# A rebuilt order of work in the front, and the second chunk's expert units on VectorE alone, in an eight-core audio layer kernel

## The chip, the cores and the metric

One Trainium2 chip, 8 cores. Each core computes one sequence of the batch of 8 and nothing is exchanged. The time is that of the slowest core on the device, in microseconds (us), the median of the runs.

## The reference, cut to what matters

Three blocks in a row on `x` of 8 x 750 x 128 in fp32: a convolution block with a feed-forward part and a max pooling over 3 tokens (748 tokens are left), a linear attention with decay, and a mixture of experts. `LN` is a layer norm without parameters.

```
h = silu(conv1(x)); h = silu(conv3(h)); y = LN(expand(h) + x) * g + b
z = LN(w_ff2(gelu(w_ff1(y))) + y) * g + b;   h = maxpool3(z)

n = LN(h); q, k = elu(...) + 1;  v;  decay = cumsum(log(0.9 + 0.1 sigmoid(...)))
h = h + rmsnorm(out_w @ (num / den))        # causal, 8 heads of 16

f = LN(LN(h)) * g + b
group = argmax of 2; top 2 of its 4 experts by softmax -> comb (tokens x 8)
hid = silu(a) * b of f @ expert_in          # one hidden layer for all experts
h = h + shared(f) + sum over e of comb[:, e] * (hid @ expert_out[e].T) + biases
```

The last line is the work of the tail: for each tile of 128 tokens, eight products of 128 columns, each scaled per token and added.

## The kernel before, in words

The 748 tokens are cut into two chunks, c = 0 (382 tokens) and c = 1 (366), each of three tiles of 128. Each chunk goes through the 40 steps named in `STEPS`, from `compress` over `conv`, `ln1`, `y`, `ff1`, `ln2`, `z`, `pool`, `ln3`, `hn`, `v`, `qk`, `ktm`, `cum`, then the attention tile by tile (`s` scores, `n` numerators, `t` turning them back), `at`, `out`, `res`, `f`, `gate`, `h0` to `h3`, `shared`, `cnt`, to the expert units `e0` to `e5`. Below, a step with a prime (ln2') is that of chunk 1.

Each of the four engines TensorE (PE), ScalarE (ACT), VectorE (DVE) and GpSimd (POOL) runs a program of its own, and the order in which it takes the steps of both chunks is a string in `ORDERS`: 0 is the next step of chunk 0, 1 that of chunk 1, w the next piece of the preparation of weights. `walk` follows the string. Engines wait for each other on counting semaphores, so an instruction waits for its input and for all that stands ahead of it in its engine's queue.

`FILLS` says how many matmuls of 128 x 256 on the tile `busy` TensorE runs ahead of a step (`keep_busy`, line 355). They compute nothing; they keep TensorE active while it would wait. There are 130 of them.

The weight preparation: `fold` on TensorE centres two weight matrices, VectorE copies them back (`folded`), writes bias rows for the matmuls (`elu_biases`, `split_biases`, lines 866 to 893), and in 8 pieces rounds weights to a high part `w_hi` (line 901), of which GpSimd makes the rest `w_lo` (line 306). A layer norm is: TensorE product on centred weights, squares on ScalarE (line 692), the power -1/2 on GpSimd (line 315), the product on VectorE (`normalise`, line 913).

An expert unit is half a tile's experts: six matmuls of 512 columns on TensorE (lines 669 to 671) into one bank of PSUM. Unit n of tile j = n // 2 uses bank n % 2. Even units are scaled and added by VectorE, four products of 128 columns, alternately into `held` and `acc` (line 1107). Odd units are scaled by ScalarE (line 811) and added by GpSimd in four additions (lines 335 to 341), which end with the tile's `chunk_done`; the last unit of chunk 1 is VectorE's too and ends with an addition (line 1114). SyncE then stores the six tiles in order, chunk 0 first (line 287).

Of the kernel before, what the change touches and what calls it, by code (L numbers as in the profile page):

```python
# [17 lines left out]
ALU = mybir.AluOpType  # L18
# [4 lines left out]
POOL = 3  # L23
# [34 lines left out]
def _layout():  # L58
    at = 0
    for name, width in [  # L60
# [31 lines left out]
ORDERS = dict(  # L92
    PE="00011000100110100010100100010110001010001111101010011001101000111101101110101111",
    ACT="00011000110010100001000110010101000101011101100100101101011000110111111010110111",
    DVE="1010000w010110w0010011000w010w10100100w010ww1w010110111011010100100110101111010111011101",
    POOL="0010001001000w11111011101101ww101001ww0110w0100w0011w01001000100011011100001111011001111",
)
# [4 lines left out]
FILLS = [  # L102
    dict(compress=14, conv=3, ln1=3, ff1=3, ln2=3, z=18, hn=4, v=1, ktm=7, out=5, gate=1, cnt=3, e0=2, e1=5, e2=1, e3=1),
    dict(conv=2, ln1=3, ff1=4, ln2=12, z=3, pool=6, cum=1, s0=6, out=5, f=6, gate=6, h0=1, e4=1),
]
FREE_BANK = dict(compress=2, conv=1, ln1=0, y=0, ff1=1, ln2=3, z=0, pool=0, ln3=1, hn=2, v=3, qk=3, ktm=1, cum=2, s0=3,
                 t1=3, t2=3, at=3, out=3, f=2, gate=2, h0=2, h1=1, cnt=1, e0=1, e1=2, e2=2, e3=2, e4=2, e5=2)
# [18 lines left out]
def build(nc, wpack, wsplit, brow, bexp, x, out):  # L126
    with ExitStack() as ctx:
# [111 lines left out]
        def keeps_state(c, j):  # L239

            return c == 0 or j < TILES - 1

        def on_dve(c, n):

            return n % 2 == 0 or (c == 1 and n == 2 * TILES - 1)

# [45 lines left out]
        def _(pool):  # L292
            TT = nc.gpsimd.tensor_tensor
            nc.gpsimd.memset(brow_s[:, :], 0.0).then_inc(padded, 1)
            nc.gpsimd.memset(bexp_s[:, :], 0.0).then_inc(padded, 1)
            nc.gpsimd.memset(elu_s[:, :], 0.0).then_inc(padded, 1)
            nc.gpsimd.memset(minus1[:, :], -1.0).then_inc(padded, 1)
            nc.gpsimd.memset(cnt9[0][:, :, :], 0.0).then_inc(padded, 1)
            nc.gpsimd.memset(cnt9[1][:, :, :], 0.0).then_inc(padded, 1)
            pool.wait_ge(made, MADE - 2)  # L300
# [47 lines left out]
        def _(pe):  # L348
# [7 lines left out]

            def fold():

                for n, name in enumerate(("expand_in", "ff2_in")):
                    last = mm(PS[0:HALF + 1, BANKS - 1, n * D:(n + 1) * D], w(name), w("center", 0, D), start=True,  # L360
                              stop=True)
                last = nc.tensor.transpose(PS[0:4, BANKS - 1, 2 * D:3 * D], twice[:, :], w("ident"))
                last.then_inc(folded_pe, 1)

            pe.wait_ge(busy_ready, 2)
# [3 lines left out]
            def steps(c):  # L369
# [44 lines left out]

                if c == 0:
                    pe.wait_ge(w_next, 16)
                    pe.wait_ge(made, MADE)
                    fold()
                pe.wait_ge(pads, PADS)
                if c:  # L420
                    residual(xs[c], c, 2)
                pe.wait_ge(s["h1_ready"], 2 - c)
# [6 lines left out]
                last.then_inc(s["pe_conv"], 1)  # L429
                if c == 0:  # L430
                    residual(xs[c], c, 2)
                yield "conv"
# [222 lines left out]
                for n in range(2 * TILES):  # L655

                    j, half = n // 2, n % 2
                    keep_busy(c, f"e{n}")
                    if n == 0:
                        pe.wait_ge(s["low_ready"], 2)  # L660
                    if n >= 2 and on_dve(c, n - 2):
                        pe.wait_ge(s["acc"], dve_sums(c, n - 2))
                    elif n >= 2:
                        pe.wait_ge(s["prod_ready"], act_products(c, n - 2))
                    dst = PS[:, B + half, :]
                    for hh in range(2):
                        cols = hh * EXP * D + half * BANK, hh * EXP * D + (half + 1) * BANK
                        hi, lo = h_hi[c][hh][:, tile(j)], h_lo[c][hh][:, tile(j)]
                        mm(dst, hi, part("expert_out", 0, *cols), start=hh == 0, stop=False)  # L669
                        mm(dst, hi, part("expert_out", 1, *cols), start=False, stop=False)  # L670
                        last = mm(dst, lo, part("expert_out", 0, *cols), start=False, stop=hh == 1)  # L671
                    last.then_inc(s["pe_exp"], 1)
                    yield f"e{n}"

            walk("PE", steps)


        @block.scalar
        def _(act):
# [5 lines left out]
            def steps(c):  # L685
# [134 lines left out]
        def _(dve):  # L820
# [15 lines left out]
            MS(h1[1][HALF:D, FRONT[1]:FRONT[1] + 1], 0.0).then_inc(pads, 1)  # L836
            MS(xs[1][:, FRONT[1] + 1:WIDE + 1], 0.0).then_inc(pads, 1)
            for c in range(2):
                MS(h2[c][HALF:HALF + 1, :], 1.0).then_inc(pads, 1)
                MS(g[c][HALF:HALF + 1, :], 1.0).then_inc(pads, 1)  # L840
                MS(h[c][:, POOLED[c]:WIDE], 0.0).then_inc(pads, 1)
                MS(vd[c][:, :, :, HE:HP], 0.0).then_inc(pads, 1)
            MS(h2[1][0:HALF, FRONT[1]:WIDE], 0.0).then_inc(pads, 1)
            V.memset(second[:, :], -1.0).then_inc(b_split, 1)
            V.memset(ones2_f[:, :], 1.0)
            dve.wait_ge(b_split, 1)
            dve.wait_ge(padded, 6)
            V.memset(second[0:EXP + 1, 0:1], 0.0)
            V.memset(second[0:1, 1:2], 0.0)
            for n in range(2):  # L850
                one = n * (EXP + 1) + EXP
                for c in range(2):
                    last = V.memset(cnt9[c][:, :, one:one + 1], 1.0)
            last.then_inc(b_split, 1)
            dve.wait_ge(w_first, 16)
# [4 lines left out]
            V.tensor_scalar(w("center", 0, D), w("ident"), 1.0 / D, None, ALU.subtract).then_inc(made, 1)  # L860
            dve.wait_ge(folded_pe, 1)
            lo = WCOLS["expand"][0]
            V.tensor_copy(W[0:HALF + 1, lo:lo + 2 * NC1].rearrange("p (a n) -> p a n", a=2)[:, :, 0:D],
                          PS[0:HALF + 1, BANKS - 1, 0:2 * D].rearrange("p (a n) -> p a n", a=2)).then_inc(folded, 1)

            def elu_biases():

                dve.wait_ge(padded, 6)
                V.tensor_scalar_add(elu_s[0:4, :], PS[0:4, BANKS - 1, 2 * D:3 * D], 1.0).then_inc(padded, 1)
                V.tensor_tensor(pick[:, 0:2], w("ident", 0, 2), w("ident", 2, 4), ALU.add)  # L870
# [23 lines left out]

            def weights():
                elu_biases()
# [10 lines left out]
            def steps(c):  # L907
# [190 lines left out]
                for n in range(2 * TILES):  # L1098
                    j, half = n // 2, n % 2
                    if on_dve(c, n):  # L1100
                        dve.wait_ge(s["pe_exp"], n + 1)
                        for e in range(EG):
                            src = PS[:, CB * c + half, e * D:(e + 1) * D]
# [3 lines left out]
                            V.scalar_tensor_tensor(dst, src, comb[c][:, j, half, e:e + 1], dst, ALU.mult,  # L1107
                                                   ALU.add).then_inc(s["acc"], 1)
                            done += 1
                    if c == 1 and n == 2 * TILES - 1:  # L1110

                        dve.wait_ge(s["acc"], done)
                        dve.wait_ge(s["chunk_done"], TILES - 1)
                        V.tensor_tensor(held[c][:, j, :], held[c][:, j, :], acc[c][:, j, :],
                                        ALU.add).then_inc(s["chunk_done"], 1)
                    yield f"e{n}"
# [91 lines left out]
```

## Time and profile before

| | us |
|---|---|
| median of 3 runs | 105.63 (105.59 to 105.86) |
| the profiled execution's own time | 105.87 |
| its span, first to last instruction, slowest core (core 5) | 103.7 |
| spans of the 8 cores | 102.4 to 103.7 |
| TensorE busy | 95.3 (92%) |
| VectorE, ScalarE, GpSimd busy | 63.1, 47.2, 35.2 |

The profile is of one execution. Busy TensorE includes the fills. Times within the span count from its start; the 2.2 us between span and own time lie around it. TensorE's ends are modelled, so starts are the safer numbers. In the chain of waits each row begins where the one before it released it.

### The profile page before, as it was taken

To read this page: it belongs to the slowest core of one execution; us is meant where nothing else is said; L and a number is where in the kernel's file an instruction comes from. 1 tells how busy PE (TensorE), PEld (TensorE's weight loads), DVE (VectorE), ACT (ScalarE), POOL (GpSimd) and SP (SyncE) were. 2 spreads that over 40 slices of the span, in tenths; PEclk is the share of its full clock that TensorE was granted. 3 is DMA by queue.
4 is the path that set the end of the run, shared out by engine and by line. 5 is a ranking of instruction groups with operands and counts; after the bars stand their busy time and mean duration, and the time that the engine had idled before them with its cause. 6 is when DMAs were issued, how large, how long until landed. Compare 5 with 4: busy or idle time off the path is not lost.

```text
span 103.7 us, 1850 instructions; the slowest of 8 cores (102.4 to 103.7 us)
## 1 busy us (share of the span) xinstructions
PE 95.3 (92%) x667; PEld 77.5 (75%) x667; DVE 63.1 (61%) x208; ACT 47.2 (46%) x138; POOL 35.2 (34%) x54
## 2 busy tenths in 40 slices
PE   1999998999979999999969899999999999999960
PEld 1946757978968864879934489999899998878730
DVE  5731049785226879488769953994774399270471
ACT  4023547704948356474230147474139954417400
POOL 7100020430630019303771211333213095706970
PEclk9999999999999999999999999999999999999999
DMA  2979910000000000000000000000000000000011
GB/s 45 263 180 298 303 57 9 0 0 0 0 0 3 6 0 0 0 0 0 6 0 0 0 0 6 0 0 0 0 3 0 0 6 25 0 25 0 0 50 47
DMA packets 1749, 3.46 MB, mean 33 GB/s; under 512 B 205, under 2 KB 1483, under 8 KB 1613
## 3 DMA queue, kind: packets, MB, share of 16 engines
q1 hardware_dynamic: 1597, 3.25, 12.0%
q10 hardware_dynamic: 144, 0.11, 0.3%
q8 instruction: 5, 0.08, 0.3%
q14 instruction: 3, 0.02, 0.1%
HBM read 2.97 MB, written 0.38 MB: 32 GB/s over the span
## 4 chain that ended last, share of the span: by engine, by line
PE 83%; ACT 7%; DVE 7%; issue 1%
PE PS L355 14%; PE PS L530 6%; PE PS L669 5%; PE PS L671 5%; PE PS L670 5%; PE PS L624 3%; PE PS L551 3%; PE PS L625 3%; PE PS L629 3%; PE PS L643 3%; PE PS L496 2%; PE PS L376 2%; PE PS L387 2%; PE PS L570 2%; PE PS L393 2%; PE PS L409 2%
## 5 line engine op out<-in xcount | busy, mean ns | idle before, releaser
L355 PE MATMUL PS<-busy 128*128 128x256 f32 x130 | 24.2, 317 | 2.2 <-DVE busy L824 2.2
L355 PEld LDWEIGHTS PS<-busy 128*128 128x128 f32 x130 | 19.2, 207 | 4.4 <-DVE busy L824 2.2
L315 POOL TENSOR_TENSOR rstd<-var,weights 128x3 f32<-128x3 f32 x6 | 5.3, 891 | 30.0 <-ACT squares L692 30.0
L306 POOL TENSOR_TENSOR w_lo<-split_staged,w_hi 128x384 fp32r<-128x384 f32 x8 | 8.0, 1007 | 7.0 <-DVE w_hi L901 7.0
L811 ACT ACTIVATE scores<-PS,comb 128x128 f32<-128x128 f32 x20 | 5.7, 370 | 8.9 <-PE PS L671 8.9
L913 DVE TENSOR_TENSOR normed<-PS,rstd 128x384 f32<-128x384 f32 x6 | 3.3, 556 | 10.4 <-POOL rstd L315 10.4
L669 PE MATMUL PS<-w_hi,h_hi 128*128 128x512 f32 x24 | 9.5, 396 | 0.0
L671 PE MATMUL PS<-w_hi,h_lo 128*128 128x512 f32 x24 | 9.5, 395 | 0.0
L670 PE MATMUL PS<-w_lo,h_hi 128*128 128x512 f32 x24 | 9.5, 394 | 0.0
L530 PE MATMUL PS<-q_own,k 64*128 64x512 f32 x24 | 8.2, 639 | 1.2 <-DVE scores L980 1.2
L1107 DVE SCALAR_TENSOR_TENSOR held<-PS,comb,held 128x128 f32<-128x128 f32 x14 | 4.9, 347 | 7.3 <-PE PS L671 7.3
L980 DVE TENSOR_TENSOR scores<-PS,weights 128x512 f32<-128x512 f32 x12 | 7.7, 683 | 0.9 <-PE PS L530 0.9
L692 ACT ACTIVATE squares<-PS 128x130 f32<-128x130 f32 x18 | 4.8, 274 | 4.1 <-PE PS L393 2.1
L759 ACT ACTIVATE num<-PS 128x256 f32<-128x256 f32 x6 | 2.3, 378 | 7.5 <-PE PS L551 7.5
L624 PE MATMUL PS<-f_hi,w_hi 128*128 128x384 f32 x16 | 5.6, 349 | 0.0
L335 POOL TENSOR_TENSOR scores<-scores 128x256 f32<-128x256 f32 x5 | 3.7, 738 | 5.0 <-ACT scores L811 5.0
L625 PE MATMUL PS<-f_hi,w_lo 128*128 128x384 f32 x16 | 5.4, 336 | 0.0
L671 PEld LDWEIGHTS PS<-w_hi,h_lo 128*128 128x128 f32 x24 | 4.5, 187 | 1.1
L530 PEld LDWEIGHTS PS<-q_own,k 64*128 64x128 f32 x24 | 2.8, 184 | 3.3 <-issue 2.6
L669 PEld LDWEIGHTS PS<-w_hi,h_hi 128*128 128x128 f32 x24 | 4.5, 188 | 1.0 <-ACT scores L811 0.2
L670 PEld LDWEIGHTS PS<-w_lo,h_hi 128*128 128x128 f32 x24 | 4.5, 188 | 0.8
L1107 DVE SCALAR_TENSOR_TENSOR acc_odd<-PS,comb,acc_odd 128x128 f32<-128x128 f32 x14 | 4.8, 343 | 0.0
(202 smaller groups left out, 222.8 us busy)
## 6 DMA issues: line engine op xcount, KB each, us to landing
split_staged<-wsplit SPq DMA_DIRECT2D x1, 1536.0 KB, 10.4
weights<-wpack SPq DMA_DIRECT2D x1, 705.0 KB, 8.1
out<-held SPq DMA_DIRECT2D x4, 64.0 KB
x<-x_cm SPq DMA_DIRECT2D x1, 192.5 KB, 3.0
x<-x_cm SPq DMA_DIRECT2D x1, 183.5 KB, 3.4
weights<-wpack SPq DMA_DIRECT2D x1, 161.0 KB, 3.4
weights<-wpack ACTq DMA_DIRECT2D x1, 104.0 KB, 3.2
out<-held SPq DMA_DIRECT2D x1, 63.0 KB
```

The costliest lines, as they stand in the source:

```text
L306: TT(w_lo[:, cols], staged[:, cols], w_hi[:, cols].bitcast(F32), ALU.subtract).then_inc(w_low, 1)
L315: TT(rstd[c][:, :], var[c][:, :], w("halfneg"), ALU.pow).then_inc(s["rstd_ready"], 1)
L355: mm(PS[:, CB * c + FREE_BANK[name], 0:BUSY], busy[:, 0:D], busy[:, :], start=True, stop=True)
L530: mm(PS[:, B + 2 + r, :].rearrange("p (a n) -> p a n", a=GH), k[c][rows, tile(j)], q_own[c][rows, :, tile(j)], start=True, stop=True, tile ...
L624: mm(dst, part(name, 0, lo, hi), f_hi[c][:, :], start=True, stop=False)
L625: mm(dst, part(name, 1, lo, hi), f_hi[c][:, :], start=False, stop=False)
L669: mm(dst, hi, part("expert_out", 0, *cols), start=hh == 0, stop=False)
L670: mm(dst, hi, part("expert_out", 1, *cols), start=False, stop=False)
L671: last = mm(dst, lo, part("expert_out", 0, *cols), start=False, stop=hh == 1)
L811: last = A(prod[c][k % 2][:, e, :], bank(c, 1, e * D, (e + 1) * D), ACT.Identity, scale=comb[c][:, j, 1, e:e + 1])
L980: V.tensor_tensor(sm[c][j % 2][:, b, :, :], src, causal, ALU.mult).then_inc(s["masked"], 1)
L1107: V.scalar_tensor_tensor(dst, src, comb[c][:, j, half, e:e + 1], dst, ALU.mult, ALU.add).then_inc(s["acc"], 1)
```

## The change

It gives each engine a new order of steps and TensorE new fills (141 for 130, among them 23 ahead of f, 18 ahead of y' and z' each, 8 ahead of e5'). With the orders expanded, TensorE's new front reads: compress, conv, fold, compress', ln1, conv', y, ln1', ff1, ln2, y', z, ff1', pool, ln2', ln3, z', hn, pool', v, qk, ln3', ktm, cum, s0, s1, hn', n0, s2, n1, v', qk', t0, n2, t1, ktm', t2, cum', at, s0', out, s1', res, n0', s2', n1', t0', f, gate. Before, it read: compress, conv with the fold in it, ln1, compress', conv', y, ff1, ln2, ln1', z, pool, y', ff1', ln3, ln2', hn, v, qk, z', ktm, pool', cum, s0, ln3', s1, n0, s2, hn', n1, v', qk', t0, n2, t1, ktm', t2, cum', at, out, res, s0', s1', n0', s2', n1', f, t0', gate. The tail read shared', cnt', e0', e4, e1', e5, e2', e3', e4', e5' and now reads shared', cnt', e0', e1', e4, e2', e3', e5, e4', e5'.

Six other edits: the residual of chunk 0 comes ahead of its convolution as chunk 1's did; the fold is a weight step of TensorE, and the copy of its result, the elu rows and the bias rows are three weight steps of VectorE; six memsets go from VectorE to GpSimd, and GpSimd's memsets wait for the fill tile; ScalarE loads the exponential table after ln3 for chunk 0 only; all units of chunk 1 are VectorE's (`ON_POOL`), which adds `acc` to `held` after each tile; and the last unit of chunk 1 is computed in two halves of 256 columns in two banks, with `acc` added to `held` first and then four products one after the other into `held`.

```diff
 FILLS = [
-    dict(compress=14, conv=3, ln1=3, ff1=3, ln2=3, z=18, hn=4, v=1, ktm=7, out=5, gate=1, cnt=3, e0=2, e1=5, e2=1, e3=1),
-    dict(conv=2, ln1=3, ff1=4, ln2=12, z=3, pool=6, cum=1, s0=6, out=5, f=6, gate=6, h0=1, e4=1),
+    dict(compress=14, y=4, ln2=2, z=3, pool=1, ln3=1, v=2, ktm=3, cum=6, s0=1, f=23, gate=3, h0=1, cnt=2, e0=3, e1=2, e2=1),
+    dict(conv=2, ln1=1, y=18, z=18, pool=1, cum=1, out=5, f=6, gate=7, h0=2, e5=8),
 ]
+ON_POOL = ((1, 3, 5), ())
...
         def on_dve(c, n):
-            return n % 2 == 0 or (c == 1 and n == 2 * TILES - 1)
+            return n not in ON_POOL[c]
...
+            def weights():
+                pe.wait_ge(w_next, 16)
+                pe.wait_ge(made, MADE)
...
+                yield "fold"
...
-                if c:
-                    residual(xs[c], c, 2)
+                residual(xs[c], c, 2)
                 pe.wait_ge(s["h1_ready"], 2 - c)
...
-                    dst = PS[:, B + half, :]
+                    pieces = [(half, half * BANK, (half + 1) * BANK)]
+                    if last_unit(c, n):
+                        pieces = [(1, BANK, BANK + BANK // 2), (2, BANK + BANK // 2, 2 * BANK)]
...
-                nc.scalar.preload_act_table_set("natural_log_exp_and_others")
+                if c == 0:
+                    nc.scalar.preload_act_table_set("natural_log_exp_and_others")
...
             def weights():
+                dve.wait_ge(folded_pe, 1)
...
+                yield "folded"
                 elu_biases()
+                yield "elu rows"
                 split_biases()
+                yield "bias rows"
...
+                        if half:
+                            dve.wait_ge(s["acc"], done)
+                            if j:
+                                dve.wait_ge(s["chunk_done"], j)
+                            V.tensor_tensor(held[c][:, j, :], held[c][:, j, :], acc[c][:, j, :],
+                                            ALU.add).then_inc(s["chunk_done"], 1)
+                    if last_unit(c, n):
                         dve.wait_ge(s["acc"], done)
+                        V.tensor_tensor(held[c][:, j, :], held[c][:, j, :], acc[c][:, j, :], ALU.add).then_inc(s["acc"], 1)
+                        done += 1
+                        for e in range(EG):
+                            dve.wait_ge(s["pe_exp"], n + 1 + e // 2)
+                            dve.wait_ge(s["acc"], done)
+                            if e == EG - 1:
+                                dve.wait_ge(s["chunk_done"], TILES - 1)
+                            V.scalar_tensor_tensor(held[c][:, j, :], bank(c, 1 + e // 2, e % 2 * D, (e % 2 + 1) * D),
+                                                   comb[c][:, j, half, e:e + 1], held[c][:, j, :], ALU.mult,
+                                                   ALU.add).then_inc(s["chunk_done"] if e == EG - 1 else s["acc"], 1)
+                            done += 1
```

## Rows read from the trace of the kernel before

**Rows 1.** The page: busy time (share of the span) and instructions; granted clock by slice.

```profile
PE 95.3 (92%) x667; PEld 77.5 (75%) x667; DVE 63.1 (61%) x208; ACT 47.2 (46%) x138; POOL 35.2 (34%) x54
...
PEclk9999999999999999999999999999999999999999
```

**Rows 2.** Chain of waits, front: start us, us, engine, output, line, count.

```profile
2.19 3.36 PE PS L355 x14
...
7.97 0.70 PE PS L360 x4
...
9.72 0.87 PE PS L387 x6
...
10.95 0.72 PE PS L393 x6
11.67 0.45 PE PS L409
...
15.38 1.28 ACT L708
...
19.55 2.14 PE PS L355 x18
21.69 0.33 PE PS L376 x3
...
24.92 0.68 PE PS L470 x6
...
29.66 0.96 PE PS L487 x6
...
35.57 1.06 PE PS L530 x4
...
41.86 0.24 PE PS L545 x2
```

**Rows 3.** The tile rstd: count, duration ns min/median/max, first and last start.

```profile
L315 POOL TENSOR_TENSOR rstd<-var,weights x6: 842/852/1082, 12.9 to 38.5; 128x3 f32<-128x3 f32 x6
```

**Rows 4.** Timeline of VectorE: first and last instruction of the bias rows block.

```profile
16.82 0.17 DVE L885 TENSOR_SCALAR ties<-weights 128x16 f32<-128x16 f32 x1
...
19.40 0.35 DVE L892 SCALAR_TENSOR_TENSOR bexp_r<-bexp_h,second,bexp_s 128x128 fp32r<-128x128 f32 x1
```

**Rows 5.** Line 980, the masks: count, duration ns min/median/max.

```profile
L980 DVE TENSOR_TENSOR scores<-PS,weights x12: 674/681/692, 36.7 to 59.3; 128x512 f32<-128x512 f32 x12
```

**Rows 6.** Chain of waits, middle: the transposes of `at`, a stretched s-step, f.

```profile
49.88 0.38 PE PS L582 x3
...
57.40 1.63 PE PS L530 x4
...
60.03 0.48 PE PS L376 x3
```

**Rows 7.** Chain of waits, tail.

```profile
98.70 0.24 PE PS L669
...
100.14 0.35 DVE held L1107
...
100.92 0.36 DVE acc_odd L1107
101.30 0.29 DVE held L1114
```

**Rows 8.** Lines 1092 (VectorE) and 329 (GpSimd), duration ns min/median/max, timeline.

```profile
L1092 DVE TENSOR_TENSOR comb<-rt,rr x2: 185/464/743, 70.4 to 86.4; 128x24 f32<-128x24 f32 x2
...
86.11 1.01 POOL L329 TENSOR_TENSOR h_lo<-k_exp,h_hi 128x384 fp32r<-128x384 f32 x1
...
86.42 0.74 DVE L1092 TENSOR_TENSOR comb<-rt,rr 128x24 f32<-128x24 f32 x1
```

**Rows 9.** Spans of the cores and mean granted TensorE clock.

```profile
core 2: 102.4 us, clock 0.995
...
core 5: 103.7 us, clock 1.000
```

More of the change, by code:

```diff
@@ L92 @@
 ORDERS = dict(
[L93 to L96, printed above, removed]
+    PE="00w101010010101010100100001000110001010101011110010011001100001111101101111011011",
+    ACT="00100101001110001001000100010110010011001110100010101001111000111111111100101101",
+    DVE="00ww01100w10101w0w10w01w100w0001w0w010011w0000011110100111010110100101010111110101110011101",
+    POOL="10010100101w0w10010w11010w0000w11100001011100101ww001w1001010100010101111010111110110101",
 )
@@ L241, in keeps_state, with last_unit @@
             return c == 0 or j < TILES - 1
+        def last_unit(c, n):
+            return c == 1 and n == 2 * TILES - 1
         def on_dve(c, n):
-            return n % 2 == 0 or (c == 1 and n == 2 * TILES - 1)
+            return n not in ON_POOL[c]
         def dve_sums(c, n):
@@ L293, in _ @@
             TT = nc.gpsimd.tensor_tensor
[L294 to L299, printed above, removed]
+            MS = nc.gpsimd.memset
+            pool.wait_ge(busy_ready, 2)
+            MS(brow_s[:, :], 0.0).then_inc(padded, 1)
+            MS(bexp_s[:, :], 0.0).then_inc(padded, 1)
+            for c in range(2):
+                MS(h[c][:, POOLED[c]:WIDE], 0.0).then_inc(pads, 1)
+            for c in range(2):
+                MS(vd[c][:, :, :, HE:HP], 0.0).then_inc(pads, 1)
+            MS(elu_s[:, :], 0.0).then_inc(padded, 1)
+            MS(minus1[:, :], -1.0).then_inc(padded, 1)
+            MS(second[:, :], -1.0).then_inc(b_split, 1)
+            MS(ones2_f[:, :], 1.0)
+            MS(cnt9[0][:, :, :], 0.0).then_inc(padded, 1)
+            MS(cnt9[1][:, :, :], 0.0).then_inc(padded, 1)
             pool.wait_ge(made, MADE - 2)
@@ L355, in keep_busy @@
                     mm(PS[:, CB * c + FREE_BANK[name], 0:BUSY], busy[:, 0:D], busy[:, :], start=True, stop=True)
-            def fold():
+            def weights():
+                pe.wait_ge(w_next, 16)
+                pe.wait_ge(made, MADE)
                 for n, name in enumerate(("expand_in", "ff2_in")):
@@ L413, in steps @@
                 keep_busy(c, "conv")
[L415 to L418, printed above, removed]
+                pe.wait_ge(w_next, 16)
+                pe.wait_ge(made, MADE)
                 pe.wait_ge(pads, PADS)
-                if c:
-                    residual(xs[c], c, 2)
+                residual(xs[c], c, 2)
                 pe.wait_ge(s["h1_ready"], 2 - c)
@@ L429, in steps @@
                 last.then_inc(s["pe_conv"], 1)
-                if c == 0:
-                    residual(xs[c], c, 2)
                 yield "conv"
@@ L664, in steps @@
                         pe.wait_ge(s["prod_ready"], act_products(c, n - 2))
-                    dst = PS[:, B + half, :]
[L666 to L672, printed above, removed]
+                    pieces = [(half, half * BANK, (half + 1) * BANK)]
+                    if last_unit(c, n):
+                        pieces = [(1, BANK, BANK + BANK // 2), (2, BANK + BANK // 2, 2 * BANK)]
+                    for b, lo_col, hi_col in pieces:
+                        dst = PS[:, B + b, 0:hi_col - lo_col]
+                        for hh in range(2):
+                            cols = hh * EXP * D + lo_col, hh * EXP * D + hi_col
+                            hi, lo = h_hi[c][hh][:, tile(j)], h_lo[c][hh][:, tile(j)]
+                            mm(dst, hi, part("expert_out", 0, *cols), start=hh == 0, stop=False)
+                            mm(dst, hi, part("expert_out", 1, *cols), start=False, stop=False)
+                            last = mm(dst, lo, part("expert_out", 0, *cols), start=False, stop=hh == 1)
+                        last.then_inc(s["pe_exp"], 1)
                     yield f"e{n}"
-            walk("PE", steps)
+            walk("PE", steps, weights)
         @block.scalar
@@ L837, in _ @@
             MS(xs[1][:, FRONT[1] + 1:WIDE + 1], 0.0).then_inc(pads, 1)
+            MS(h2[1][0:HALF, FRONT[1]:WIDE], 0.0).then_inc(pads, 1)
             for c in range(2):
@@ L840, in _ @@
                 MS(g[c][HALF:HALF + 1, :], 1.0).then_inc(pads, 1)
[L841 to L854, printed above, removed]
             dve.wait_ge(w_first, 16)
@@ L860, in _ @@
             V.tensor_scalar(w("center", 0, D), w("ident"), 1.0 / D, None, ALU.subtract).then_inc(made, 1)
[L861 to L864, printed above, removed]
             def elu_biases():
                 dve.wait_ge(padded, 6)
+                dve.wait_ge(b_split, 1)
+                MS(second[0:EXP + 1, 0:1], 0.0)
+                MS(second[0:1, 1:2], 0.0)
+                for n in range(2):
+                    one = n * (EXP + 1) + EXP
+                    for c in range(2):
+                        last = MS(cnt9[c][:, :, one:one + 1], 1.0)
+                last.then_inc(b_split, 1)
                 V.tensor_scalar_add(elu_s[0:4, :], PS[0:4, BANKS - 1, 2 * D:3 * D], 1.0).then_inc(padded, 1)
@@ L895, in weights @@
             def weights():
+                dve.wait_ge(folded_pe, 1)
+                lo = WCOLS["expand"][0]
+                V.tensor_copy(W[0:HALF + 1, lo:lo + 2 * NC1].rearrange("p (a n) -> p a n", a=2)[:, :, 0:D],
+                              PS[0:HALF + 1, BANKS - 1, 0:2 * D].rearrange("p (a n) -> p a n", a=2)).then_inc(folded, 1)
+                yield "folded"
                 elu_biases()
+                yield "elu rows"
                 split_biases()
+                yield "bias rows"
                 dve.wait_ge(w_staged, 16)
@@ L1099, in steps @@
                     j, half = n // 2, n % 2
-                    if on_dve(c, n):
+                    if on_dve(c, n) and not last_unit(c, n):
                         dve.wait_ge(s["pe_exp"], n + 1)
                         for e in range(EG):
-                            src = PS[:, CB * c + half, e * D:(e + 1) * D]
                             dst = (held, acc)[e % 2][c][:, j, :]
@@ L1106, in steps @@
                                 dve.wait_ge(s["acc"], done - 1)
-                            V.scalar_tensor_tensor(dst, src, comb[c][:, j, half, e:e + 1], dst, ALU.mult,
-                                                   ALU.add).then_inc(s["acc"], 1)
+                            V.scalar_tensor_tensor(dst, bank(c, half, e * D, (e + 1) * D), comb[c][:, j, half, e:e + 1],
+                                                   dst, ALU.mult, ALU.add).then_inc(s["acc"], 1)
                             done += 1
-                    if c == 1 and n == 2 * TILES - 1:
-                        dve.wait_ge(s["acc"], done)
-                        dve.wait_ge(s["chunk_done"], TILES - 1)
-                        V.tensor_tensor(held[c][:, j, :], held[c][:, j, :], acc[c][:, j, :],
-                                        ALU.add).then_inc(s["chunk_done"], 1)
+                        if half:
[5 more added lines that the diff above has]
+                    if last_unit(c, n):
+                        dve.wait_ge(s["acc"], done)
+                        V.tensor_tensor(held[c][:, j, :], held[c][:, j, :], acc[c][:, j, :], ALU.add).then_inc(s["acc"], 1)
[9 more added lines that the diff above has]
+                            done += 1
                     yield f"e{n}"
```

## The prediction

> **What bounds the kernel now.** I read the page first: TensorE is busy 92% of the span and its granted clock shows no slice below nine tenths [rows 1]. That busy time is not all work. 130 of its matmuls are fills on the tile `busy`, and they cost 119 ns each once the clock is up (18 in 2.14 us) against 240 ns at the start (14 in 3.36 us) [rows 2]: half the rate, the 1.2 GHz level before the 2.4 GHz level. So 116 fills after the first 14 take 13.8 us, and they stand where a wait was expected. Then I read the chain of waits in order of time, to see where TensorE truly waits. Three stretches come out. In the front (to about 41.9 us, where n1 of the first chunk starts) TensorE follows a chain of small steps that goes round the engines; its slow hops are the ScalarE table load at 15.38 and the GpSimd power, 0.85 us, with the VectorE normalise behind it [rows 2, 3]. In the middle (49.9 to 60.0) VectorE masks scores at 0.68 us each, 12 in all, while it also owes the residual statistics of the first chunk [rows 5, 6]. In the tail TensorE runs expert units back to back, 1.4 us each (98.70 to about 100.1), and VectorE ends the kernel 1.5 us after it [rows 7].
>
> **The front.** All starts below are those of the slowest core. Before, the fold (0.70 us) stands between the first silu and the first convolution, and the residual (0.87 us) behind it [rows 2]. Now the residual comes ahead of the convolution, in the wait for the silu, and the fold behind it, in the next wait. The gain is between 0 (the residual runs at half rate, 1.7 us, and just replaces fold and fills) and 0.7; I take 0.4 for the convolution. Ahead of ln1 there now stand the fold again and compress of chunk 1 (0.45 us for its first half [rows 2], 0.75 estimated in all), so ln1 starts at about 10.6 for 10.95: -0.35. The moved memsets cost nothing: GpSimd has only power work, the first of it at 12.9 us [rows 3], and VectorE loses about 1.1 us of them ahead of the centring matrix, which is needed at 7.0.
>
> y follows ln1 by the same hops, at 14.05. The table load waits for conv of chunk 1, which now ends 1.3 us earlier (13.2: ln1 ends at 11.3, two fills, a residual and a convolution follow); so it runs 14.1 to 15.4 instead of from 15.38 [rows 2] and is out of the way when ff1's result is there at 15.95. The gelu gains 0.75.
>
> VectorE's bias rows block (16.82 to 19.75, 2.9 us [rows 4]) stood between y and the ln2 normalise and delayed that. Now it starts at 15.3, behind y, and ends at 18.25, while the squares and powers of ln1 (chunk 1) and ln2 end at 18.85 and 19.9. It is hidden, and z comes at 20.55, ready just after 18 fills (from 17.65 to 19.8), y' and 3 fills: -1.1 against 21.69 [rows 2]. If that cover were gone, each 0.1 us over 0.6 would be paid. pool, ln3 follow: 23.6 to 23.8, -1.1 against 24.92. GpSimd has two weight pieces of 1.0 us in its queue ahead of the ln2 power of chunk 1 and the ln3 power; by my times the second ends at 24.75, when the power for chunk 1 is due, and 18 fills ahead of z' (to 26.8) cover it. v starts at 28.5, -1.2 against 29.66.
>
> From v to s0 there are 6 fills fewer (-0.7), z' and a bias have gone ahead (-0.5), and ln3' with its transposes (1.05) has come in: again -1.2, s0 at 34.35 for 35.57. Behind s0 the ln3' step is now missing (-1.2), but it had covered the mask. VectorE must first finish vd, about 1.3 us after cum, then the mask at 0.68 us [rows 5], so TensorE waits 0.8 us. s1, which was stretched by 0.3 us through its own mask wait, is stretched little. n1 starts at 40.0: -1.9 against 41.86. Up to the transposes of `at` the order is the same, so -1.9 stands there (48.0 for 49.88) [rows 6]. The dropped table load of chunk 1 (1.28 us of ScalarE) was not on the chain.
>
> **The middle.** From the end of `at` to f it took 9.8 us, with 11 fills (1.3 us) and about 2.3 us of mask waits, one s-step at 1.63 us instead of 1.06 [rows 6, 2]. Now s0' (1.06) replaces the 5 fills ahead of out, and s1', n0', s2', n1', t0' (1.1, 0.85, 1.06, 0.85, 0.6) run behind it, then 23 fills (2.7). With out ending 2.0 after `at`, 0.1 of wait, the sum is 2.0 + 0.1 + 4.5 + 2.7 = 9.3. VectorE's side: masks s0' and s1' to 3.85, o scaled 4.4, residual and statistics 6.6, GpSimd power 7.6, normalise 8.5. So the fills, not VectorE, set f; -0.4, and t0' is done as well, but the wait for ScalarE's f swallows that. Running sum -2.3. Up to h0' three fills fewer stand ahead of f' and two more behind, one of those in a wait: -0.2. Running sum -2.5.
>
> **The tail.** The work moved off ScalarE and GpSimd was hidden, so moving it is worth nothing by itself: VectorE ended the kernel, not they. VectorE must keep up: a unit is four products, 0.26 us from start to start (100.14 to 100.92) plus 0.1, and every second one an add 0.38 after the last start [rows 7]; 1.15 and 1.45 us against TensorE's 1.4, with chunk 0 taking two slots of TensorE and only one of VectorE. It keeps up. On the old time scale, e4' ends at 98.4 (two fills and a short wait less than 98.70). VectorE then works to 99.9 with the early add. The 8 fills take 0.95, e5' in two halves ends at 100.05 and 100.75. The four last products depend on each other, so they step by 0.38, not 0.26: 100.1 + 3 x 0.38 + 0.35 = 101.6, against 101.30 + 0.29 = 101.59 [rows 7]. Without the fills it would be 101.4. The tail gives 0; bounds: -0.2, and +0.4.
>
> What speaks against the tail: an instruction of VectorE with two SBUF operands took 0.74 us once and 0.185 the other time; the long one began in a GpSimd subtraction of 1.01 us and ended with it [rows 8]. The adds now on VectorE have two SBUF operands, and chunk 0's last GpSimd chain runs just then. At 99.6 the add has 0.2 us of slack; a wait of a GpSimd add, some 0.5 us, costs up to 0.3. I take 0.1. By the Trainium skill, SBUF — State Buffer, on the shared port pair, such a VectorE instruction and GpSimd exclude each other for a whole instruction; by that rule each add that meets GpSimd is paid in full, the trace agrees.
>
> **Sum.** -1.9 - 0.4 - 0.2 + 0 + 0.1 = -2.4 us. The profiled execution's own time is 105.87 (span 103.7), 0.24 over the median 105.63. So 103.5 on its scale, 103.2 on the median's.
>
> **Rivals.** *The front gain is half lost in a queue.* The powers of ln2' and ln3 stand in GpSimd's queue behind weight pieces, and those wait for VectorE casts placed behind the pooling. One piece late is 1.0 us on the chain (the 18 fills no longer hide it), two are 2. For: my margin there is about 0.1 us. Against: z' comes first and has 1 us of cover. Time 104.2 to 105.2, chance 0.20.
> *More is gained.* Waits before were costed low, since ends of matmuls are modelled; the half-rate stretch may hold back less with useful work in it. Core 2, which differs from core 5 mostly at the start, is 1.3 us shorter [rows 9]. Time 101.9 to 102.6, chance 0.12.
> *The gain is lost altogether*, both of the front's powers late and the add late: 105.3 to 105.9, chance 0.05.
> *Slower: TensorE falls to 1.2 GHz.* The front has 9 fills fewer up to n1 and a new wait of 0.8 us behind s0. In the half-rate stretch work takes double, as the first fills did [rows 2]. It decides from 2.4 us of full-rate work on; at 3 us the time is 106.2. Against: the mask waits of the middle, 0.6 us within one s-step [rows 6], left the granted clock up [rows 1]. Chance 0.06. By the Trainium skill, TensorE: Matmul & The Clock Gate, on the HAM clock gate, idleness takes the clock to half and activity brings it back; the rows show only the rise.
> That chunk 1's units would not move is excluded: `on_dve` reads `ON_POOL`, whose second entry is empty.
>
> **Numbers.** My forecast, 102.7 to 103.8, has 0.57. Range 102.3 to 105.0: it leaves out some of the best case, the lost gain and the slower case, 0.18. A difference under 0.3% (0.3 us) can't be told from none. Faster 0.88, same 0.05, slower 0.07.
>
> **What would show it.** The table load of chunk 1's gelu starts about 14.1; n1 of chunk 0 at about 40.0; f at about 57.7; last VectorE products 0.38 apart, after 8 fills; the span 101.2 to 101.4. It is wrong if ln3's power starts later than 25.9, if f waits for VectorE, or if granted clock falls.

## The result, and the profile after

| | before | after |
|---|---|---|
| median (lowest to highest) | 105.72 us (105.35 to 105.86, 6 runs) | 104.82 us (104.2 to 106.7, 6 runs) |
| the profiled execution's own time | 105.87 | 104.87 |
| span of its slowest core | 103.7 (core 5) | 102.8 (core 1) |
| span of core 5 | 103.7 | 102.5 |

The ratio after to before is 0.989 (95% interval 0.986 to 0.993): faster by about 1.1 us. The forecast was 103.2, 2.4 us faster; the time lies inside the range 102.3 to 105.0. The ratio leaves out executions in which a core ran long at a lower granted clock; of 13 executions of the changed kernel (these six and the seven of `again`) that is five, at 106.5 to 109.1 us. The median of all 13 is 104.87; what the clock has to do with it is the subject of s1_fills below.

The page of after, of its slowest core, answers to [rows 1]: busy time and the granted clock by slice.

```profile
PE 96.5 (94%) x684; PEld 79.1 (77%) x684; DVE 65.9 (64%) x212; ACT 43.5 (42%) x129; POOL 32.1 (31%) x52
...
PEclk9999999999999859999999999999999999999999
```

Slices 14 and 15, at about 33.4 to 38.5 us, are at eight and five tenths. Before, no slice was. The mean granted clock of core 1 is 0.983 over a span of 102.8 us, that of core 5 1.000 over 102.5 us ([rows 9] before). So core 1 sets the time by the clock, and core 5, which set it before, is the one to compare step by step. The chain of waits of after, core 5, from the start to f (start us, us, engine, output, line, count), answers to [rows 2] and [rows 6]. In the changed kernel line 368 is a fill (355 before), 481 ln3 (470), 498 v (487), 541 an s-step (530), 556 and 562 an n-step (545, 551), 593 the transposes of `at` (582):

```profile
1.52 3.35 PE PS L368 x14
...
13.65 0.55 PE PS L392 x3
...
23.34 0.94 PE PS L481 x6
...
28.19 0.81 PE PS L498 x6
...
34.09 1.11 PE PS L541 x4
35.20 0.68 DVE scores L994
36.02 1.63 PE PS L541 x4
...
40.00 0.43 PE PS L556 x2
...
48.21 0.38 PE PS L593 x3
48.59 1.06 PE PS L541 x4
...
50.02 0.67 PE PS L601 x6
50.69 1.45 PE PS L541 x4
52.14 0.43 PE PS L556 x2
52.57 0.57 PE PS L562 x16
53.15 1.10 PE PS L541 x4
...
55.25 0.43 PE PS L573 x2
55.68 0.39 PE PS L581 x4
56.07 2.80 PE PS L368 x23
58.87 0.34 PE PS L392 x3
```

The reader is to see three things. The fills start at 1.52 for 2.19, a gain that no step of the forecast had. The transposes of `at` come at 48.21 for 49.88, 1.67 earlier, of 1.9 forecast. From their end to f it takes 10.28 us (48.59 to 58.87) for 9.77 before: the middle, forecast 9.3, lost 0.5 instead of gaining 0.4. The tail of the same chain answers to [rows 7]:

```profile
97.00 0.95 PE PS L368 x8
...
98.69 0.36 DVE held L1138
...
99.15 0.36 DVE held L1138
...
99.61 0.36 DVE held L1138
...
100.05 0.35 DVE held L1138
```

The 8 fills and four dependent products are there. The products start 0.46, 0.46 and 0.44 us apart, and the last ends at 100.40 for 101.59, so core 5 ends 1.19 us earlier. By stretches, on core 5: -1.67 us to `at`, +0.5 in the middle, about -0.4 from f to the last two units, about +0.4 in the tail.

### The profile page after: what moved, and what is told of

It is laid out like the page before. It is cut to its first block, busy times and chain, and to the rows that moved or that the text cites. A ratio compares the mean times of both kernels' runs of the same rounds, so it can differ in the third digit from the quotient of the medians.

```text
span 102.8 us, 1881 instructions; the slowest of 8 cores (101.6 to 102.8 us)
## 1 busy us (share of the span) xinstructions
PE 96.5 (94%) x684; PEld 79.1 (77%) x684; DVE 65.9 (64%) x212; ACT 43.5 (42%) x129; POOL 32.1 (31%) x52
## 4 chain that ended last, share of the span: by engine, by line
PE 86%; DVE 6%; ACT 2%; issue 1%; POOL 1%; DVEq 0%; POOLq 0%; ACTq 0%
PE PS L368 17%; PE PS L541 8%; PE PS L684 5%; PE PS L686 5%; PE PS L685 5%; PE PS L562 3%; PE PS L392 3%; PE PS L635 3%; PE PS L636 3%; PE PS L640 3%; PE PS L654 3%; PE PS L507 3%; PE PS L581 2%; PE PS L409 2%; PE PS L556 2%; PE PS L481 2%
## 5 line engine op out<-in xcount | busy, mean ns | idle before, releaser
L368 PEld LDWEIGHTS PS<-busy 128*128 128x128 f32 x141 | 20.2, 204 | 2.3 <-DVE busy L840 1.5
L684 PE MATMUL PS<-w_hi,h_hi 128*128 128x512 f32 (+1 forms) x26 | 9.8, 379 | 0.0
L685 PE MATMUL PS<-w_lo,h_hi 128*128 128x512 f32 (+1 forms) x26 | 9.8, 377 | 0.0
L686 PE MATMUL PS<-w_hi,h_lo 128*128 128x512 f32 (+1 forms) x26 | 9.8, 377 | 0.0
L541 PE MATMUL PS<-q_own,k 64*128 64x512 f32 x24 | 8.7, 708 | 0.9 <-DVE scores L994 0.9
L1120 DVE SCALAR_TENSOR_TENSOR held<-PS,comb,held 128x128 f32<-128x128 f32 x16 | 5.5, 346 | 4.1 <-PE PS L686 4.0
L827 ACT ACTIVATE scores<-PS,comb 128x128 f32<-128x128 f32 x12 | 3.4, 369 | 9.9 <-PE PS L686 9.9
L332 POOL TENSOR_TENSOR rrms<-ss,weights 128x3 f32<-128x3 f32 x2 | 1.7, 850 | 14.6 <-ACT squares L783 14.6
L1120 DVE SCALAR_TENSOR_TENSOR acc_odd<-PS,comb,acc_odd 128x128 f32<-128x128 f32 x16 | 5.5, 342 | 0.0
L348 POOL TENSOR_TENSOR scores<-scores 128x256 f32<-128x256 f32 x3 | 2.2, 740 | 9.2 <-ACT scores L827 9.2
```

The costliest lines, as they stand in the source:

```text
L368: mm(PS[:, CB * c + FREE_BANK[name], 0:BUSY], busy[:, 0:D], busy[:, :], start=True, stop=True)
L541: mm(PS[:, B + 2 + r, :].rearrange("p (a n) -> p a n", a=GH), k[c][rows, tile(j)], q_own[c][rows, :, tile(j)], start=True, stop=True, tile ...
L1120: V.scalar_tensor_tensor(dst, bank(c, half, e * D, (e + 1) * D), comb[c][:, j, half, e:e + 1], dst, ALU.mult, ALU.add).then_inc(s["acc"], 1)
```

## The experiments

All were timed beside the kernel before; ratios are to that.

**again.** The changed kernel as it is.

> The changed kernel once more, as the yardstick of the runs beside it. Theory: the time is about 1 us under the kernel before (104.2 to 104.9), and in some executions single cores show a mean granted clock of 0.96 to 0.98, because TensorE idles 0.9 us behind s0 of chunk 0 and falls to half its clock. Rival: the low clocks were an accident of the first six runs and don't come back.

Measured: 105.05 us (ratio 0.991, 0.989 to 0.994). In 4 of 7 executions at least one core had a mean granted clock of 0.983 or less: cores at 0.963 or 0.964 had spans of 104.5 to 104.8 us, those at 0.983 of 102.9 to 103.0, those near 1.0 of about 102.1. The longest execution, 109.07, is not explained by this: its last core took 107.0 us at a clock of 0.996. Of 46 executions of the kernel before that were timed beside the experiments, one (118.3 us, two cores at 0.816) had cores below 0.99. The gain of about 1 us is real, and so is the clock's share.

**start_wait.** The kernel before with one line of the change:

```diff
+            pool.wait_ge(busy_ready, 2)
             nc.gpsimd.memset(brow_s[:, :], 0.0).then_inc(padded, 1)
```

> The kernel before with one line more: GpSimd's memsets wait until VectorE has made the fill tile. Theory (VectorE's cast of the fill tile, 0.97 us before and 0.30 after, is held up by GpSimd's memset of brow_s): the cast takes 0.30 us, the fills begin at 1.52 instead of 2.19 and the whole kernel moves by 0.6 to 0.7 us. Rival: the start was not on the path of the end, because the clock rises at its own time: under 0.3 us.

Measured: 105.11 us, ratio 0.995 (0.994 to 0.997): 0.5 us, half of what the whole change gives. The timeline of before, VectorE and GpSimd at the start:

```profile
1.17 0.97 DVE L824 CAST busy<-scores 128x256 fp32r<-128x256 f32 x1
...
0.74 1.11 POOL L294 MEMSET brow_s<- 128x1218 f32 x1 [0.29 <-POOLq L1201]
```

The same of start_wait:

```profile
1.17 0.29 DVE L825 CAST busy<-scores 128x256 fp32r<-128x256 f32 x1
...
1.52 1.11 POOL L295 MEMSET brow_s<- 128x1218 f32 x1 [1.07 <-DVE busy L825]
```

The cast takes 0.29 alone and ended at 2.14 beside the memset, which ended at 1.85: that is the memset's end plus 0.29. It was blocked, not slowed. By the Trainium skill, SBUF — State Buffer, on who interferes with whom, such a cast can use the port pair that VectorE shares with GpSimd, and the loser waits for the whole instruction; the rows agree.

**f_fills_14.** The changed kernel with 14 fills ahead of f of chunk 0:

```diff
-    ... s0=1, f=23, gate=3, ...
+    ... s0=1, f=14, gate=3, ...
```

> The changed kernel with 14 fills ahead of f instead of 23. Theory: the normalise of f is ready at 57.6 and f begins at 58.7 only because of the fills, so 9 fills of 0.119 us less give 1.0 us, down to where the normalise ends, if the clock stays up. Rival: something else is as late as the fills, and under 0.4 us is gained.

Measured: 103.24, 103.33 and, with two cores at 0.983, 104.33 us; ratio of these three 0.981 (0.977 to 0.985). The two with all clocks at 1.0 are 0.9 to 1.4 us below the executions of the changed kernel with none fallen (104.2 to 104.6). Its chain of waits, core 5:

```profile
55.73 1.72 PE PS L368 x14
57.45 0.44 PE PS L392 x3
```

Nine fills went, 1.1 us, and f still followed the fills with nothing idle: in the kernel after, VectorE's normalise of f was done at 57.62 and TensorE took f up at 58.71 (timeline). The last 9 of the 23 covered no wait. With 14 the fills end just behind the normalise (57.27 by the same timeline of f_fills_14), so fewer fills than 14 would gain some 0.2 us there at most. The clock still fell on a core in 4 of 6 executions, so those fills did not guard it either.

**weights_later.** One VectorE weight piece behind the pooling, GpSimd's two pieces behind the power of ln3:

```diff
-    DVE="00ww01100w10101w0w10w01w...",
-    POOL="10010100101w0w10010w11010w...",
+    DVE="00ww01100w101010ww10w01w...",
+    POOL="100101001010100ww10w11010w...",
```

> The changed kernel with the first weight piece of VectorE (w3) moved behind the pooling, and the first two weight pieces of GpSimd moved behind the power of ln3 of chunk 0. Theory: the second maximum of the pooling (1.25 us beside a GpSimd subtraction, 0.56 elsewhere) takes 0.56 us again and ln3, v, s0 come 0.6 to 0.7 us earlier. Rival: the 18 fills ahead of z' set hn, and under 0.3 us is gained.

Measured: ratio 0.989 (0.987 to 0.991), as the change. The timeline of after, core 0, VectorE's pooling and the GpSimd piece beside it:

```profile
22.12 1.24 DVE L954 TENSOR_TENSOR h<-max,z 128x382 f32<-128x382 f32 x1
...
21.70 1.25 POOL L319 TENSOR_TENSOR w_lo<-split_staged,w_hi 128x384 fp32r<-128x384 f32 x1 [2.34 <-DVE w_hi L915]
```

And of weights_later, core 0:

```profile
21.65 0.56 DVE L954 TENSOR_TENSOR h<-max,z 128x382 f32<-128x382 f32 x1
```

So the collision was real, 0.68 us, and gone; yet nothing was won. Relative to the second transposes of the front (19.13 for 19.46), h ended 0.82 us earlier, but ln3 started only 0.31 earlier (22.78 for 23.42), for TensorE has work without a gap ahead of it. The rest went where the transposes of k wait for VectorE. TensorE's timeline of weights_later, core 0:

```profile
30.56 0.49 PE L397 MATMUL PS<-weights,h 128*128 128x128 f32 x3
...
31.62 0.55 PE L397 MATMUL PS<-weights,k 128*128 128x128 f32 x3 [0.21 <-DVE k L967]
...
33.73 1.13 PE L541 MATMUL PS<-q_own,k 64*128 64x512 f32 x4
```

After has 31.22, 31.46, 31.97 and 34.09 there, without the wait. Of the 0.66 us by which the transposes of h were early, 0.36 is left at s0, and 0.33 of that was there at the start.

**s1_fills.** 7 fills in the new wait ahead of s1 of chunk 0:

```diff
-    ... s0=1, f=23, ...
+    ... s0=1, s1=7, f=23, ...
```

> The changed kernel with 7 fills in the wait ahead of s1 of chunk 0, into a free bank of chunk 1. Theory: they lie in the 0.87 us of mask wait, so a core with the clock up takes the same time, and no core's mean granted clock falls to 0.96 or 0.98 any more; every execution is within 105. Rival (the low clocks come from elsewhere, or by chance): they stay in about half of the executions, up to 106.7.

Measured: 104.47 us, ratio 0.988 (0.987 to 0.990), no core below 0.99 in any execution. Where the clock fell is seen in the windows of after, core 1 (stretch us, length and busy TensorE with its instructions, granted clock, DMA share, GB/s):

```profile
34.00:35.00 1.00, 0.13 (x3) 1.00 0.00 0
35.00:36.00 1.00, 1.00 (x3) 0.62 0.00 0
36.00:37.00 1.00, 1.00 (x3) 0.50 0.00 0
...
38.00:39.00 1.00, 1.00 (x16) 0.67 0.00 0
```

TensorE waits, and right behind the wait its clock falls to half, 1.2 GHz for 2.4 GHz, for some 3 us. A fall can also last some 7 us, and such a core has a mean of 0.960 to 0.967. So it is on core 3 of weights_later, where it began at the same place and the clock was 0.50 in each microsecond from 36 to 42:

```profile
41.00:42.00 1.00, 1.00 (x5) 0.50 0.00 0
```

The timeline of core 1 of after, s1:

```profile
34.89 2.58 PE L541 MATMUL PS<-q_own,k 64*128 64x512 f32 x4 [0.87 <-DVE scores L994]
```

and the same on core 5, where the clock stayed up:

```profile
36.02 1.63 PE L541 MATMUL PS<-q_own,k 64*128 64x512 f32 x4 [0.87 <-DVE scores L994]
```

The same wait of 0.87 us, and one core falls while the other does not; what decides that, these rows don't show. Over all runs the tally is plain. Kernels with the wait left empty (after, again, f_fills_14, weights_later, units_back, no_e5_fills) had a core at 0.984 or less in 31 of 43 executions (in one of the 31, at 116.76 us, these were four cores at 0.82 to 0.83, as low as two are in the 118.3 of the kernel before); the eight kernels with the 7 fills in 0 of 35. In all eight cores that fell in the profiled executions, the fall began within 1 us behind this wait. By the Trainium skill, TensorE: Matmul & The Clock Gate, on the HAM clock gate, idleness takes the clock to half and activity brings it back; the rows of core 1 agree, and core 5, which waited as long, kept its clock.

**units_back.** The changed kernel with units 1 and 3 of chunk 1 on ScalarE and GpSimd again:

```diff
-ON_POOL = ((1, 3, 5), ())
+ON_POOL = ((1, 3, 5), (1, 3))
```

> The changed kernel with the units 1 and 3 of chunk 1 again scaled by ScalarE and added by GpSimd. Theory: these units were hidden on either side, so the time of the changed kernel stays, within 0.3 us. Rival: VectorE's adds in the tail cost something, and 0.3 to 0.6 us are gained by giving them back.

Measured: 107.06 us over 12 executions, 10 of them with a fallen clock. The ratio, 0.996 (0.994 to 0.998), is that of the four up to 105.58, two of which had a core at 0.983; the two with no core fallen took 104.90 and 105.14, some 0.4 us more than the changed kernel's (104.2 to 104.6). I had forecast that moving the units is worth nothing, so this needed a kernel without the clock in it (y2_units_s1).

**no_e5_fills.** The 8 fills ahead of e5' taken out:

```diff
-    ... h0=2, e5=8),
+    ... h0=2),
```

> The changed kernel without the 8 fills ahead of e5 of chunk 1. Theory: VectorE's products of e4 and the add end just when the first half of e5 does now (98.58 and 98.65), so only 0.1 us is gained of 0.95 us of fills. Rival: TensorE sets the end, and 0.7 us or more is gained.

Measured: inconclusive, 5 of 6 executions had a fallen clock and the sixth took 104.55. In the profiled executions the median spans of the two dies were 101.9 and 101.7 us, against 102.1 and 102.0 in again. That speaks for a cost of 0.2 to 0.3 us for the 8 fills, and against the rival's 0.7, but it is one execution against one.

**three_edits.** f=14, s1=7 and no fills at e5' together.

> The changed kernel with 14 fills ahead of f, 7 ahead of s1 of chunk 0 and none ahead of e5 of chunk 1. Theory: 1.0 us from f and 0.1 from e5, and no low clocks: 103.2 to 103.5 in every execution, against 105.6 before. Rival: the clocks fall elsewhere instead, and the executions scatter up to 105 or more.

Measured: 103.45 us (103.15 to 103.5), ratio 0.978 (0.976 to 0.979). The timeline of TensorE, core 5, shows the 7 fills in the wait, and s1 not later for them:

```profile
33.94 1.13 PE L541 MATMUL PS<-q_own,k 64*128 64x512 f32 x4
35.00 1.09 PE L368 MATMUL PS<-busy 128*128 128x256 f32 x7
36.02 1.54 PE L541 MATMUL PS<-q_own,k 64*128 64x512 f32 x4
```

**y3_no_wait.** three_edits without GpSimd's wait at the start:

```diff
-            pool.wait_ge(busy_ready, 2)
```

> The kernel of three_edits, without GpSimd's wait for the fill tile ahead of its memsets, so that GpSimd's first memset runs beside VectorE's cast of the fill tile again. It takes out alone what start_wait put in alone. Theory: the cast takes 0.97 us again instead of 0.30, the fills start 0.5 to 0.7 us later and the whole is 0.5 us slower than three_edits: ratio 0.982 to 0.984. Rival: the front has slack behind its first fills (the first input arrives when it arrives), so the late start is absorbed in the 14 fills and the time is that of three_edits within 0.2 us (0.976 to 0.980).

Measured: 104.04 us, ratio 0.984 (0.983 to 0.986): 0.6 us slower than three_edits (0.7 by the ratios). The wait is worth 0.5 to 0.7 us in either kernel; the front does not absorb it.

**y1_old_end.** three_edits with the last unit in one piece:

```diff
         def last_unit(c, n):
-            return c == 1 and n == 2 * TILES - 1
+            return False
```

> The kernel of three_edits, with the last unit of chunk 1 computed in one piece again: its four products go alternately into held and acc, and acc is added to held at the end, as in the kernel before; all other units of chunk 1 stay VectorE's. My theory: in the kernel after, e4' ended at 97.0 on core 5 and the last four products, each waiting for the one before, stepped by 0.455 us and ended the kernel at 100.40. In one piece e5' ends at 98.4, four products start 0.26 apart and the addition comes 0.38 after the last start and takes 0.29: the end comes at about 99.9. So 0.3 to 0.5 us less than three_edits, a ratio to the kernel before of 0.973 to 0.975. Rival: the halves pay for themselves, since VectorE works on the first half while TensorE computes the second; then it is equal or up to 0.3 us slower than three_edits (ratio 0.978 to 0.981).

Measured: 103.45 us, ratio 0.979 (0.978 to 0.980), the same as three_edits: my theory missed. But its mechanism had happened. From the first product of e4' to VectorE's end, three_edits takes 3.34 us (95.97 to 99.31), y1_old_end 2.85 (94.96 to 97.81), both core 5. The last rows of three_edits, VectorE's timeline and SyncE's stores (count, duration ns min/median/max, first and last start):

```profile
97.61 1.70 DVE L1138 SCALAR_TENSOR_TENSOR held<-PS,comb,held 128x128 f32<-128x128 f32 x4
...
L292 SPq DMA_DIRECT2D out<-held x6: 336/359/427, 83.6 to 99.3; - x6
```

Of y1_old_end: VectorE's addition, GpSimd's last addition (tile 2 of chunk 0), the stores.

```profile
97.52 0.29 DVE L1127 TENSOR_TENSOR held<-held,acc_odd 128x128 f32<-128x128 f32 x1
...
96.44 0.45 POOL L354 TENSOR_TENSOR held<-held,scores 128x128 f32<-128x128 f32 x1
...
L292 SPq DMA_DIRECT2D out<-held x6: 343/387/452, 82.5 to 98.2; - x6
```

In three_edits the last store starts with the end of the last product (99.3). In y1_old_end the result is ready at 97.81 and its store starts at 98.2. SyncE stores chunk 0's last tile ahead of all of chunk 1; GpSimd ends that tile at 96.89, and four stores, some 0.43 us each, then go out one after the other.

**y2_units_s1.** s1_fills with units 1 and 3 of chunk 1 back (the edit of units_back).

> The kernel of s1_fills (the kernel after, with 7 fills ahead of s1 of chunk 0, which kept the granted clock up), with units 1 and 3 of chunk 1 scaled by ScalarE and added by GpSimd again. It separates the clock from the units, which units_back could not. Theory: GpSimd ends chunk 0's last tile later, behind e1' and e3', so SyncE has four stores to issue at the end and the last leaves some 0.6 us later after the last product: 0.4 to 0.6 us slower than s1_fills, 104.9 to 105.1, ratio 0.992 to 0.995. Rival, as in my prediction: the moved work was hidden, so the two are within 0.2 us (ratio 0.987 to 0.990), and units_back was slow through the clock alone. The granted clock stays at 0.99 or more on all cores by both.

Measured: 104.95 us, ratio 0.994 (0.992 to 0.995), no clock fallen: 0.5 us slower than s1_fills with the clock up in both. VectorE's end, GpSimd's last addition and the stores, core 5:

```profile
97.72 1.70 DVE L1138 SCALAR_TENSOR_TENSOR held<-PS,comb,held 128x128 f32<-128x128 f32 x4 [0.20 <-PE PS L686]
...
98.33 0.45 POOL L354 TENSOR_TENSOR held<-held,scores 128x128 f32<-128x128 f32 x1
...
L292 SPq DMA_DIRECT2D out<-held x6: 342/386/452, 83.7 to 100.1; - x6
```

The last result is ready at 99.42 and stored from 100.1 on, since GpSimd, with unit 3's chain ahead, ends chunk 0's last tile only at 98.78. Three more kernels test the queue, all with this order of stores:

```diff
-            for c in range(2):
-                for j in range(TILES):
+            for c, j in ((0, 0), (0, 1), (1, 0), (1, 1), (0, 2), (1, 2)):
```

**z1_end_stores**, on y1_old_end:

> y1_old_end with SyncE's stores in another order: the first two tiles of chunk 1 ahead of the last of chunk 0. In y1_old_end GpSimd ended chunk 0's last tile at 96.89 on core 5, SyncE then issued four stores one after the other, the last at 98.2, though the last addition had ended at 97.81. Theory: that queue is what swallowed the gain of the old end; only one store then stands ahead of the last, which goes out at 97.85: 0.35 to 0.45 us less than y1_old_end (103.45 to about 103.05, ratio 0.974 to 0.976). Rival: the end is set by something else (the transfer itself, other cores), no change (0.978 to 0.980).

**z2_units_stores**, on y2_units_s1:

> y2_units_s1 with the same new order of stores. In y2_units_s1 GpSimd ended chunk 0's last tile at 98.78 on core 5, the last product ended at 99.42 and the last store was issued at 100.1. Theory: with two stores ahead of it gone the last store goes out at 99.5, 0.6 us earlier: the time falls from 104.95 to 104.3 to 104.5 and is within 0.2 us of s1_fills (ratio 0.987 to 0.989), so moving units 1 and 3 is worth nothing where the stores don't queue. Rival: the loss came from VectorE or TensorE waiting for GpSimd's additions, and it stays (0.992 to 0.995).

**z3_three_stores**, on three_edits:

> three_edits with the same new order of stores: the control. There the last product ended at 99.31 on core 5 and the last store was issued at 99.3, with no queue ahead of it to lose. Theory: no change beyond 0.1 us (ratio 0.977 to 0.979). Rival: fewer stores side by side at the end make each of them shorter, 0.2 us less or more.

Measured: z1 102.88 us, ratio 0.974 (0.972 to 0.976), 0.57 less than y1_old_end. z2 104.17, ratio 0.986 (0.984 to 0.988), 0.78 less than y2_units_s1. z3 103.27, ratio 0.978 (0.976 to 0.980), the ratio of three_edits. So both queues were real, and the order of stores gives nothing that can be told from none where nothing queues. With the new order on both sides the end in one piece is the better one by 0.4 us (z1 against z3), which is what y1_old_end had been meant to show. The last rows of z1, core 1, its slowest: VectorE and SyncE.

```profile
98.66 0.29 DVE L1127 TENSOR_TENSOR held<-held,acc_odd 128x128 f32<-128x128 f32 x1
...
L292 SPq DMA_DIRECT2D out<-held x6: 317/337/372, 83.7 to 99.0; - x6
```

The last store starts at 99.0, with the end of the addition (98.95). z1_end_stores beats both kernels: 2.8 us below before, 1.6 to 1.9 below after.

## Why the prediction was wrong

The sign held and the size did not: -2.4 forecast, about -1.1 measured. On core 5 the end came 1.19 us earlier, 1.2 short of the forecast: 0.2 are missing in the front, 0.9 in the middle, 0.3 in the tail, and from f to the last two units 0.2 more came than forecast. The granted clock fell, which the forecast had named as a sign of being wrong. By its own steps:

**The failed step is the sum of the middle**: "the sum is 2.0 + 0.1 + 4.5 + 2.7 = 9.3 ... So the fills, not VectorE, set f; -0.4". The mechanism was right (fills set f) and the sum mis-sized: it measured 10.28. Every term was short: to the end of out 2.10 for 2.0, s1' 1.45 for 1.2 with its wait, n0' 1.01 and n1' 1.00 (54.25 to 55.25) for 0.85 each, t0' 0.82 for 0.6, s2' 1.10 for 1.06, fills 2.80 for 2.7. The 0.85 for an n-step has no row beside it. [rows 2] ends with a state product at 0.24, where the row before it in the chain takes part of its time. An earlier n-step, n0, stands in the same chain of the kernel before with its full time, 1.00:

```profile
39.20 0.43 PE PS L545 x2
39.63 0.57 PE PS L551 x16
```

Since VectorE was done at 57.62 all the excess was pure loss, and f_fills_14 gave it back by removing fills (0.9 to 1.4 us; 1.0 in three_edits against s1_fills, which differ by the 8 fills at e5' as well). Without the excess the time would be 103.8 by this estimate, the upper edge of the forecast's own 102.7 to 103.8.

**The front** came out at -1.67 of -1.9 to `at`, and most of its times within 0.5: y 13.65 (14.05), ln3 23.34 (23.6), v 28.19 (28.5), s0 34.09 (34.35), n1 40.00 (40.0). That is luck in part, for 0.67 us of each is the earlier start of the fills, worth 0.5 to 0.7 us of the whole (start_wait, y3_no_wait). The forecast said that the moved memsets cost nothing; that they had cost something, and that the wait ahead of them removes it, I missed. With 0.67 added back the five times are 14.3, 24.0, 28.9, 34.8 and 40.7, each 0.3 to 0.7 later than forecast. So the new order itself gave 1.0 to 1.2 of the 1.9; which of its steps fell short no run takes apart. The second pooling step took 1.25 us beside a GpSimd weight piece, which was not in the forecast, but undoing that gave nothing (weights_later).

**The rivals.** "The gain is half lost in a queue", 104.2 to 105.2, has the time, but its mechanism cost nothing. The power of ln2' did stand behind a weight piece, from 24.12, when its squares were done, to 24.59 (core 5); but the powers of ln2' and ln3 then ran to 26.27 (1.68 us for both), so ln3's did not start later than 25.9, the 18 fills ahead of z' ran to 26.77, and moving the weight pieces gave nothing. "TensorE falls to 1.2 GHz" had 0.06, with the wait behind s0 as its place: this happened, just there, in 8 of 13 executions of the changed kernel. Its price was right in kind, 2.4 to 2.7 us of span on a core at 0.964 and 0.6 to 0.9 at 0.983, against cores near 1.0; its chance was far too low. I had leaned on the waits of the middle in [rows 6], which lie inside a stream of matmuls, while this one leaves TensorE with nothing. That this difference matters is an argument; no run here tests it.

**The tail**: 0 forecast, bound +0.4, about +0.4 measured. The step of dependent products is 0.455, not 0.38: I took it from an addition behind a product in [rows 7]. Three steps make 0.23. The early addition took 0.38 for 0.29 beside GpSimd; the 8 fills cost little. That the units moved off ScalarE and GpSimd are "worth nothing by itself" was wrong in this order of work by 0.5 us and right without SyncE's queue: z2_units_stores, with the units back, took 104.17 against 104.47 of s1_fills, and the intervals of the two overlap. SyncE's stores were not in the forecast at all.

**Open**: what the 8 fills at e5' cost alone; where the front's own steps fell short; why one core's clock falls at the same wait and another's does not, and why the fall lasts some 3 us on one core and 7 on another.

## What to carry to other kernels

Sum a stretch from rows that lie back to back on the engine's own timeline, not from rows of a chain that share time with their neighbour, and when fills follow it count them against the wait they are to cover: each one too many is paid in full. At the end of a kernel, follow the queue that stores the results as far as the engine that computes them: an early finish is worth nothing while earlier stores, waiting for a slower engine, stand ahead. A wait opened on TensorE has to be read in many executions and on all cores, for a single profile can show the clock intact, as that of `again` does.

## What the runs showed of the hardware that was not expected

A VectorE cast of 128 x 256, 0.29 us alone, waited for the end of a GpSimd memset (1.11 us), which reads nothing (0.97 in all), and a VectorE maximum of 128 x 382 took 1.25 for 0.56 us beside a GpSimd subtraction, which took 1.25 for 1.00. Four VectorE products of 128 columns took 0.455 us per step when each needed the one before, 0.26 when alternating between two sums. Behind one empty wait of 0.87 us the clock of one to four cores fell to half, for some 3 or some 7 us, in 30 of 43 executions, and 7 fills of 1.09 us in all ended that at no cost.
